# A graph update on one core: scatters one group later, seven gather columns on the sync engine, flags for two groups at once

## The chip, the cores and the metric

The kernel runs on one core of a Trainium2 chip. The metric is the device time of one execution in microseconds, taken as the median of several executions. Profiles are of one execution each; times inside them count from its first instruction.

## The reference

`x` is 100000 nodes of 128 features (float32), `src` and `dst` are 25000 edges, sorted by `dst`.

```python
edge_input = jnp.concatenate([x[src], x[dst]], axis=-1)
h = jax.nn.relu(edge_input @ msg_w1 + msg_b1)
message = h @ msg_w2 + msg_b2
messages = jax.ops.segment_sum(message, dst, num_segments=x.shape[0])
u = jax.nn.relu(jnp.concatenate([x, messages], axis=-1) @ upd_w1 + upd_b1)
out = layernorm(x + u @ upd_w2 + upd_b2)
```

## The kernel before, in words

The nodes are cut into 49 groups of 2048 (16 rows in each of 128 partitions), the padded edges into 49 groups of 512 (four columns of 128). Step t (50 of them) computes node tile t as if it received no message, and edge group t - 1: the two ends of each edge are turned by TensorE (PE), go through the message layers, VectorE (DVE) runs a scan along the edges that sums the messages of one destination (it multiplies the running sum with a flag from `same`, 1 where the edge has the same destination as the one before), and the result row of the destination is computed from that sum. ScalarE (ACT) copies, applies relu and normalises most rows; DVE normalises the rest.

All output rows are first stored from the node tiles by the sync engine (SP), and the rows of destinations that have edges are then overwritten by scatters of GpSimd (POOL). The order therefore has to be: store of the node tile, then scatter of the edge group.

POOL's list is written out by hand. For each group g it issues up to eight indirect DMAs that gather rows of x (four columns for `src_x`, four for `dst_x`, L871), and then, from g = LATE on, `scatter_group(g - LATE)`, four indirect DMAs into `out` (L897). The last LATE groups are scattered behind the loop. `scatter_group(g)` waits until DVE has normalised tile g + 1 (`dve_normed`), and at L913 for the landing of SP's store of node tile g + 1 (`z_stored`). It then loads a number (L902) and branches on it (L918). The gather buffers hold AHEAD = 8 groups; a gather waits for the turn (`turned`) or the residual (`z_done`) of the group seven before its own.

SP's list runs over t. Iteration t loads x for step t + 3 (`load_x`, L263, 1 MB), loads the flags of group t + 2 (`load_same`, L269, one row of DRAM spread over 128 partitions), gathers rows one by one (L290), and stores node tile t - 2 (`store`, L283, 1 MB; tile 0 in two parts at L280) when ACT and DVE have normalised it (L273, L274). The rows relieve POOL: for each group in BY_ROW the last of the four `src` columns, 128 rows, is fetched by SP over six iterations in parts of 24, 20, 24, 20, 20 and 20 rows (`BY_ROW_STEPS`), beginning six iterations ahead of the group's number. In each iteration one instruction (TENSOR_LOAD, L286) loads the part's row numbers from SBUF into SP's registers. The last group's 40 real edges of its last column go the same way, in iterations 42 to 45. BY_ROW is 8, 14, 20, 26, 32, 38: in these groups POOL issues seven gathers instead of eight, and in the last group six.

Of the kernel before, what the change touches and what calls it, by code (L numbers as in the profile page):

```python
# [13 lines left out]
P = 128  # L14
QUAD = 4
# [3 lines left out]
EDGES = W  # L19
NQ = ROWS // QUAD  # L20
RING = 4
AHEAD = 8
LATE = 6
EPS = 1e-5
BLOCKS = ROWS + QUAD

# [3 lines left out]
BY_ROW_STEPS = (24, 20, 24, 20, 20, 20)  # L30
BY_ROW_LAST = 42
# [5 lines left out]
SRC, DST, NEXT = 0, 1, 2  # L37


def gnn_resnorm(nc, x, src, dst, msg_w1, msg_b1, msg_w2, msg_b2, upd_w1, upd_b1, upd_w2, upd_b2, out):  # L40
    N, D = x.shape
    E = src.shape[0]
    GROUPS = -(-N // NODES)
# [4 lines left out]
    COLS = E_PAD // P  # L48
# [7 lines left out]
    SPLIT = 10  # L56
    REST_ROWS = E - P * (COLS - 1)
    assert 0 < REST_ROWS <= 2 * BY_ROW_STEPS[1] and sum(BY_ROW_STEPS) == P
    BY_ROW = [g for g in range(AHEAD, GROUPS - 2 * len(BY_ROW_STEPS) + 2, len(BY_ROW_STEPS))]
    assert BY_ROW[-1] <= BY_ROW_LAST and BY_ROW_LAST + 4 < GROUPS - 1  # L60
    assert E % SPLIT == 0 and N < FAR

# [4 lines left out]
    goes_on = nc.dram_tensor("goes_on", [E_PAD], BF16).ap()  # L67
# [5 lines left out]
    def has_nodes(t):  # L73
        return 0 <= t < GROUPS
# [4 lines left out]
    def by_row(g, what):  # L79

        return g in BY_ROW and what == "src" or g == GROUPS - 1

# [3 lines left out]
    turn_place, out_place = {}, {}  # L86
# [9 lines left out]
    with ExitStack() as ctx:  # L96
        def sb(name, shape, dt=F32):
            return ctx.enter_context(nc.sbuf_tensor(name, shape, dt))

        def sem(name):  # L100
            return ctx.enter_context(nc.semaphore(name))

        def sems(name, n):
            return [sem(f"{name}{q}") for q in range(n)]
# [27 lines left out]
        same = sb("same", [P, RING, W], BF16)  # L132
        src_x = sb("src_x", [P, AHEAD, QUAD, P])
        dst_x = sb("dst_x", [P, AHEAD, QUAD, P])
# [32 lines left out]
        def early(tile, q, n, dt):  # L167
# [22 lines left out]
        set_pe, set_act = sem("set_pe"), sem("set_act")  # L190
        lists_f, lists_turned, tables_made, flags_made = (
            sem(n) for n in ("lists_f", "lists_turned", "tables_made", "flags_made"))
        x_in, z_stored, same_in = sems("x_in", RING), sems("z_stored", RING), sems("same_in", RING)
        all_in, falls_made, falls_max, falls_added, unsorted_made = (
            sem(n) for n in ("all_in", "falls_made", "falls_max", "falls_added", "unsorted_made"))
        numbers_made, part_in, part_ready, compared, counted, places_made, placed = (
# [9 lines left out]
        src_by_row, rest_by_row = sems("src_by_row", 2), sem("rest_by_row")  # L206
        turned, turn_copied = sem("turned"), sem("turn_copied")
        low_made, weights_high, weights_low = sem("low_made"), sem("weights_high"), sem("weights_low")
        pre_done, u_done = sem("pre_done"), sem("u_done")
        out_done, z_done, stats_done = sem("out_done"), sem("z_done"), sem("stats_done")  # L210
        h_pre, h_done, m_pre, m_done = (sem(n) for n in ("h_pre", "h_done", "m_pre", "m_done"))
        sum_done, edge_pre_ps, edge_pre_done, edge_u_done = (
            sem(n) for n in ("sum_done", "edge_pre_ps", "edge_pre_done", "edge_u_done"))
        std_done, scale_done, shift_done = (sem(n) for n in ("std_done", "scale_done", "shift_done"))
        act_normed, dve_normed = sem("act_normed"), sem("dve_normed")
        back_in, back_out = sem("back_in"), sem("back_out")

        def first_node(g):
            return 0 if g == 0 else NODES * g - SHORT

        def wait(eng, s, value):
            if value > 0:
                eng.wait_ge(s, value)
# [24 lines left out]
        def src_gathered_to(g):  # L248
            return gathered(g) - 16 * sum(by_row(k, "src") for k in range(g % AHEAD, g + 1, AHEAD))
# [7 lines left out]
        def _(sp):  # L257
            def load_x(t):
                q = t % RING
                if t >= RING:  # L260
                    sp.wait_ge(z_done, out_place[t - RING, 3] + 1)
                rows = x[first_node(t):first_node(t) + NODES, :].rearrange("(p j) f -> p j f", j=ROWS)
                sp.dma_start(node_x[:, q], rows).then_inc(x_in[q], 16)  # L263

            def load_same(g):
                q = g % RING
                wait(sp, sum_done, g - RING + 1)
                row = goes_on[EDGES * g:EDGES * (g + 1)].rearrange("(a w) -> a w", a=1).partition_broadcast(P)
                sp.dma_start(same[:, q, :], row).then_inc(same_in[q], 16)  # L269

            def store(t):
                q = t % RING
                sp.wait_ge(act_normed, t + 1)  # L273
                sp.wait_ge(dve_normed, t + 1)  # L274
                if t == 0:

                    full = (NODES - SHORT) // ROWS
                    for a, b in ((0, full // 8 * 8), (full // 8 * 8, full)):
                        rows = out[a * ROWS:b * ROWS, :].rearrange("(p j) f -> p j f", j=ROWS)
                        sp.dma_start(rows, node_z[a:b, q]).then_inc(z_stored[q], 16)  # L280
                    return
                rows = out[first_node(t):first_node(t) + NODES, :].rearrange("(p j) f -> p j f", j=ROWS)
                sp.dma_start(rows, node_z[:, q]).then_inc(z_stored[q], 16)  # L283

            def rows_by_row(to, c, what, first, n, done):
                _, index = nc.values_load_multi_w_load_instructions(  # L286
                    list_rows[c % P:c % P + 1, c // P, what, first:first + n], engines=[mybir.EngineType.SP],
                    min_val=0, max_val=N - 1, skip_runtime_bounds_check_because="it is the number of a row of x")
                for p in range(n):
                    sp.dma_start(to[first + p:first + p + 1, :], x[bass.ds(index[p], 1), :]).then_inc(done, 16)  # L290

            def gather_by_row(t):
                for k, g in enumerate(BY_ROW):
                    part = t - (g - len(BY_ROW_STEPS))
                    if 0 <= part < len(BY_ROW_STEPS):
                        if part == 0:

                            sp.wait_ge(turned, turn_place[g - AHEAD + 1, "src"] + 1)
                        rows_by_row(src_x[:, g % AHEAD, QUAD - 1, :], QUAD * g + QUAD - 1, SRC,
                                    sum(BY_ROW_STEPS[:part]), BY_ROW_STEPS[part], src_by_row[k % 2])  # L300
                part, g = t - BY_ROW_LAST, GROUPS - 1
                if 0 <= part < 4:
                    if part == 0:
                        sp.wait_ge(turned, turn_place[g - AHEAD + 1, "src"] + 1)
                    if part == 2:
                        sp.wait_ge(z_done, out_place[g - AHEAD + 1, "edge"] + 1)
                    to, what = (src_x, SRC) if part < 2 else (dst_x, DST)
                    half = REST_ROWS // 2
                    rows_by_row(to[:, g % AHEAD, QUAD - 1, :], COLS - 1, what, part % 2 * half,
                                REST_ROWS - half if part % 2 else half, rest_by_row)  # L310

            def lists(name):
                return name.rearrange("(a b) -> a b", a=SPLIT)
# [22 lines left out]
            for what, array in ((SRC, src_pad[0:E_PAD]), (DST, dst_pad[1:1 + E_PAD]), (NEXT, dst_pad[2:2 + E_PAD])):  # L336
                rows = array.rearrange("(c p) -> c p", p=P)
# [16 lines left out]
                sp.dma_start(last_dst[:, :], dst_pad[1:E_PAD + 1].rearrange("(a g w) -> a g w", a=1, w=EDGES)[:, :, EDGES - 1]).then_inc(last_dst_in, 16)  # L354
            sp.wait_ge(goes_on_out, 16)
            load_same(0)
            load_same(1)
            load_x(2)
            sp.wait_ge(lists_in, 16 * 6)
            for t in range(STEPS + 2):  # L360
                if has_nodes(t + 3):
                    load_x(t + 3)
                if 2 <= t + 2 < GROUPS:
                    load_same(t + 2)
                gather_by_row(t)
                if has_nodes(t - 2):
                    store(t - 2)
            for q in range(RING):
# [3 lines left out]
        def _(pe):  # L372
            def turn(t, what):
                place = turn_place[t, what]
                bank = place % 2
                if what == "src":
# [4 lines left out]
                    pe.wait_ge(src_gathered[q], src_gathered_to(t - 1))  # L381
                    if t - 1 in BY_ROW:
                        k = BY_ROW.index(t - 1)
                        pe.wait_ge(src_by_row[k % 2], 16 * P * (k // 2 + 1))
# [263 lines left out]
        def _(dve):  # L648
# [60 lines left out]
            def sum_edges(t):  # L709
                g = t - 1  # L710
                dve.wait_ge(m_done, t)
                dve.wait_ge(same_in[g % RING], 16 * (g // RING + 1))
                wait(dve, sum_done, g)
                dve.tensor_tensor_scan(summed[:, t % 2, :], same[:, g % RING, :], edge_m[:, :],  # L714
                                       0.0 if g == 0 else summed[:, (t - 1) % 2, W - 1:W],
                                       ALU.mult, ALU.add).then_inc(sum_done, 1)
# [131 lines left out]
            for k in range(3):  # L848
                part = b_row[:, k:k + 1, :]
                if k:  # L850
                    dve.wait_ge(rest_made, k)
                for j in range(QUAD):
                    c = dve.tensor_copy(b_split[:, k, j:j + 1, :], part)
# [14 lines left out]
        def _(pool):  # L868
# [17 lines left out]
            def gather_dst(g):  # L886
                q = g % AHEAD
                if g < FIRST:
                    pool.wait_ge(first_in[2 * g + 1], 16)
                if g >= AHEAD:  # L890
                    pool.wait_ge(z_done, out_place[g - AHEAD + 1, "edge"] + 1)
                gather_rows(dst_x[:, q], dst_first if g < FIRST else dst_t, QUAD * g, dst_gathered[q],
                            QUAD - by_row(g, "dst"))
# [89 lines left out]
            for g in range(GROUPS):  # L983
                if g:
                    gather_src(g)
                gather_dst(g)
                if g >= LATE:
                    scatter_group(g - LATE)
            for g in range(GROUPS - LATE, GROUPS):
                scatter_group(g)  # L990
# [45 lines left out]
```

## Time and profile before

| | us |
|---|---|
| median of 3 executions | 756.14 (755.45 to 756.33) |
| the profiled execution | 754.14 |
| its span, first to last instruction | 752.5 |
| busy: PE, DVE, ACT, POOL | 699.6, 686.9, 653.1, 568.5 |
| mean granted clock of TensorE | 0.979 of full speed |

The span is what the trace covers; the profiled execution's own time is 1.6 us longer. Busy time is the sum of the durations that the profile reports for an engine's instructions. For POOL's indirect DMAs this is the issue alone: what happens from then to the landing is on the DMA engines. SP has no busy time of its own; its instructions appear as those of a queue (SPq), and POOL's sequencer as POOLq.

### The profile page before, as it was taken

The numbers are of one execution on the slowest core, as the hardware profiler recorded it, in microseconds if no ns is written. First come the engines' busy times: TensorE is split into PE (matmuls) and PEld (weight loads), VectorE is DVE, ScalarE is ACT, GpSimd is POOL, SyncE is SP. The second block draws the span as 40 slices with busy tenths as digits, with TensorE's granted clock in tenths as the row PEclk, the third lists the DMA queues.
The fourth block names the chain that finished last, engine by engine and source line by source line (L and its number), as shares of the span: only waits on it lengthen the run. The fifth ranks groups of instructions, "written<-read, shape, count | busy, mean of one in ns | idle before, by whom it ended". The sixth has DMA issues, their size and how long they took to land.

```text
span 752.5 us, 17330 instructions
## 1 busy us (share of the span) xinstructions
PE 699.6 (93%) x4521; PEld 581.8 (77%) x4521; DVE 686.9 (91%) x1505; ACT 653.1 (87%) x1429; POOL 568.5 (76%) x591
## 2 busy tenths in 40 slices
PE   2999999999999999999999999999999989799930
PEld 1788888888888888888888888888888878688720
DVE  4799999999999999999999999999999989699940
ACT  1699999999999999999999999999999989699860
POOL 6777677777777777777777777777777777777776
PEclk9999999999999999999999999999999999999975
DMA  6847656655755675575576466566659655554341
GB/s 163 290 132 223 217 174 234 215 178 196 242 192 169 210 234 184 180 250 197 172 247 210 171 217 241 171 212 209 208 175 367 212 188 189 174 177 149 119 159 41
DMA packets 46260, 148.41 MB, mean 197 GB/s; under 512 B 15536, under 2 KB 24274, under 8 KB 33619
## 3 DMA queue, kind: packets, MB, share of 16 engines
q1 hardware_dynamic: 25489, 110.80, 41.8%
q0 software_dynamic: 18560, 36.49, 15.7%
q8 instruction: 37, 0.61, 0.3%
q14 instruction: 62, 0.51, 0.2%
q10 hardware_dynamic: 2112, 0.01, 0.2%
HBM read 84.71 MB, written 64.30 MB: 198 GB/s over the span
## 4 chain that ended last, share of the span: by engine, by line
PE 74%; POOL 15%; issue 7%; DMA 2%; POOLq 1%; DVE 1%; SPq 0%; ACT 0%; ACTq 0%
PE out_ps L438 23%; PE turned_ps L398 14%; POOL out L897 6%; PE pre_ps L406 6%; PE out_ps L425 6%; PE pre_ps L403 5%; PE pre_ps L404 5%; POOL src_x L871 5%; PE edge_ps L457 4%; POOL dst_x L871 4%; PE edge_ps L403 4%; PE edge_ps L406 4%; PE edge_ps L404 4%; DMA dst_x<-in_x,dst_t 1%; DMA list_rows<-dst_pad 1%
## 5 line engine op out<-in xcount | busy, mean ns | idle before, releaser
L568 ACT ACTIVATE node_z<-node_z,shift,scale 128x128 f32<-128x128 f32 x735 | 303.0, 487 | 0.0
L897 POOL DMA_INDIRECT out<-edge_z,out_t x196 | 195.9, 999 | 62.1 <-issue 61.2
L871 POOL DMA_INDIRECT dst_x<-in_x,dst_t x187 | 179.4, 959 | 57.0 <-issue 54.6
L871 POOL DMA_INDIRECT src_x<-in_x,src_t x181 | 176.4, 975 | 55.2 <-issue 50.0
L438 PEld LDWEIGHTS out_ps<-w_out,node_u 128*128 128x128 f32 x1568 | 207.6, 193 | 6.9 <-ACT node_u L550 0.7
L438 PE MATMUL out_ps<-w_out,node_u 128*128 128x128 f32 x1568 | 207.7, 276 | 0.1
L675 DVE BATCH_NORM_STATS2 stats<-node_z 128x6 f32<-128x256 f32 x392 | 149.7, 424 | 1.8
L654 DVE TENSOR_TENSOR node_xT<-turned_ps,node_xT 128x512 fp32r<-128x512 f32 x196 | 134.4, 686 | 9.5 <-ACT node_xT L542 3.3
L670 DVE TENSOR_TENSOR node_z<-out_ps,node_x 128x512 f32<-128x512 f32 x196 | 133.4, 680 | 4.8 <-PE out_ps L438 4.2
L550 ACT ACTIVATE node_u<-pre_ps,b_u 128x512 f32<-128x512 f32 x196 | 133.6, 682 | 3.7 <-PE pre_ps L406 3.3
L542 ACT ACTIVATE node_xT<-turned_ps 128x512 fp32r<-128x512 f32 x196 | 114.8, 586 | 8.1 <-PE turned_ps L398 8.1
L398 PE MATMUL turned_ps<-ident,node_x 128*128 128x128 f32 x784 | 118.1, 274 | 0.0
L403 PE MATMUL pre_ps<-node_xT,upd_parts 128*128 128x512 f32 x196 | 114.1, 582 | 0.0
L398 PEld LDWEIGHTS turned_ps<-ident,node_x 128*128 128x128 f32 x784 | 96.8, 141 | 16.6
L425 PE MATMUL out_ps<-b_parts,ones 128*128 128x512 bf16 x245 | 94.2, 384 | 0.0
L406 PE MATMUL pre_ps<-node_xT,upd_parts 128*128 128x512 f32 x196 | 82.6, 421 | 0.2 <-DVE node_xT L654 0.2
L404 PE MATMUL pre_ps<-node_xT,upd_parts 128*128 128x512 f32 x196 | 77.1, 393 | 0.0
L714 DVE TENSOR_TENSOR_SCAN summed<-same,summed,edge_m 128x512 f32<-128x512 bf16 x48 | 61.0, 1271 | 2.1 <-ACT edge_m L580 2.1
L556 ACT ACTIVATE edge_u<-edge_pre,b_u 128x512 f32<-128x512 f32 x49 | 35.5, 724 | 30.9 <-DVE edge_pre L722 30.9
L695 DVE TENSOR_SCALAR edge_z<-edge_z,scale,shift 128x128 f32<-128x128 f32 x196 | 61.8, 390 | 0.0
L438 PE MATMUL out_ps<-w_out,edge_u 128*128 128x128 f32 x392 | 52.9, 279 | 4.1 <-ACT edge_u L556 4.1
L406 PEld LDWEIGHTS pre_ps<-node_xT,upd_parts 128*128 128x128 f32 x196 | 36.9, 188 | 23.6 <-DVE node_xT L654 17.1
(95 smaller groups left out, 966.6 us busy)
## 6 DMA issues: line engine op xcount, KB each, us to landing
node_x<-in_x SPq DMA_DIRECT2D x49, 1024.0 KB
out<-node_z SPq DMA_DIRECT2D x48, 1024.0 KB, 5.1
src_x<-in_x SPq DMA_DIRECT2D x808, 0.5 KB
same<-goes_on SPq DMA_DIRECT2D x49, 128.0 KB
out<-edge_z,out_t POOLq DMA_INDIRECT x196
dst_x<-in_x,dst_t POOLq DMA_INDIRECT x187
src_x<-in_x,src_t POOLq DMA_INDIRECT x181
out<-node_z SPq DMA_DIRECT2D x1, 832.0 KB
```

What stands on the lines that cost most here:

```text
L398: c = pe.transpose(turned_ps[:, bank, j * P:(j + 1) * P], rows[:, q, first + j, :], ident[:, :])
L403: pe.matmul(to, weight[LOW], xT[:, HIGH, :], start=start, stop=False)
L404: pe.matmul(to, weight[HIGH], xT[:, HIGH, :], start=False, stop=False)
L406: return pe.matmul(to, weight[HIGH], xT[:, LOW, :], start=False, stop=stop)
L425: pe.matmul(out_ps[:, place % 2, :], ones[:, :], b_parts[:, :], start=True, stop=False, skip_group_check=True)
L438: y = pe.matmul(out_ps[:, bank, j * P:(j + 1) * P], u[:, j * P:(j + 1) * P], w_out[:, :], start=False, stop=(j == QUAD - 1), skip_group_ch ...
L550: act.activation(node_u[:, k % 2, :], pre_ps[:, k % 2, :], ACT.Relu, bias=b_u[:, :]).then_inc(u_done, 1)
L568: scaled = act.activation(z, z, ACT.Identity, bias=shift[:, t % 2, b:b + 1], scale=scale[:, t % 2, b:b + 1])
L654: dve.tensor_tensor(to[:, LOW, :], turned_ps[:, place % 2, :], to[:, HIGH, :], ALU.subtract).then_inc(low_made, 1)
L675: s = dve.bn_stats(stats[:, t % 2, b0 + j:b0 + j + 2, :].rearrange("p b s -> p (b s)"), z[:, j:j + 2, :].rearrange("p b f -> p f b"))
L871: pool.indirect_dma_start(to[:, j, :], None, x[:, :], bass.IndirectOffsetOnAxis(ap=index[:, c + j:c + j + 1], axis=0)).then_inc(done, 16)
L897: pool.indirect_dma_start(out[:, :], bass.IndirectOffsetOnAxis(ap=index[:, j:j + 1], axis=0), rows[:, j, :], None, bounds_check=N - 1, oob ...
```

## The change

The scatters stand seven groups behind the gathers (LATE). BY_ROW starts at 6 and becomes 6, 12, 18, 24, 30, 36, 42: seven columns are fetched by SP, and it has rows to fetch in iterations 0 to 45 without a break. The flags are loaded for two groups in one DMA, in every second iteration. The row numbers for iteration t + 1 are loaded in iteration t, behind the wait for the normalised tile and in front of its store.

```diff
-LATE = 6
+LATE = 7
...
-    BY_ROW = [g for g in range(AHEAD, GROUPS - 2 * len(BY_ROW_STEPS) + 2, len(BY_ROW_STEPS))]
+    BY_ROW = [g for g in range(len(BY_ROW_STEPS), BY_ROW_LAST + 1, len(BY_ROW_STEPS))]
...
             def load_same(g):
-                q = g % RING
-                wait(sp, sum_done, g - RING + 1)
-                row = goes_on[EDGES * g:EDGES * (g + 1)].rearrange("(a w) -> a w", a=1).partition_broadcast(P)
-                sp.dma_start(same[:, q, :], row).then_inc(same_in[q], 16)
+                q, n = g % RING, min(2, GROUPS - g)
+                wait(sp, sum_done, g - RING + 2)
+                row = goes_on[EDGES * g:EDGES * (g + n)].rearrange("(a w) -> a w", a=1).partition_broadcast(P)
+                sp.dma_start(same[:, q:q + n, :].rearrange("p g w -> p (g w)"), row).then_inc(same_in[q // 2], 16)
+
+            def normed(t):
+                sp.wait_ge(act_normed, t + 1)
+                sp.wait_ge(dve_normed, t + 1)
 
             def store(t):
                 q = t % RING
-                sp.wait_ge(act_normed, t + 1)
-                sp.wait_ge(dve_normed, t + 1)
...
-            def rows_by_row(to, c, what, first, n, done):
+            def load_numbers(c, what, first, n):
                 _, index = nc.values_load_multi_w_load_instructions(
                     list_rows[c % P:c % P + 1, c // P, what, first:first + n], engines=[mybir.EngineType.SP],
                     min_val=0, max_val=N - 1, skip_runtime_bounds_check_because="it is the number of a row of x")
-                for p in range(n):
-                    sp.dma_start(to[first + p:first + p + 1, :], x[bass.ds(index[p], 1), :]).then_inc(done, 16)
-
-            def gather_by_row(t):
+                return index
+
+            def rows_by_row(to, index, first, done):
+                for p, i in enumerate(index):
+                    sp.dma_start(to[first + p:first + p + 1, :], x[bass.ds(i, 1), :]).then_inc(done, 16)
+
+            def numbers_of(t):
+
                 for k, g in enumerate(BY_ROW):
                     part = t - (g - len(BY_ROW_STEPS))
                     if 0 <= part < len(BY_ROW_STEPS):
...
+                        first = sum(BY_ROW_STEPS[:part])
+                        index = load_numbers(QUAD * g + QUAD - 1, SRC, first, BY_ROW_STEPS[part])
+                        return src_x[:, g % AHEAD, QUAD - 1, :], index, first, src_by_row[k % 2], g if part == 0 else None, "src"
...
+            def gather_by_row(rows):
+                if rows is None:
+                    return
+                to, index, first, done, new, name = rows
+                if new is not None and new >= AHEAD and name == "src":
+
+                    sp.wait_ge(turned, turn_place[new - AHEAD + 1, "src"] + 1)
+                if new is not None and name == "dst":
+                    sp.wait_ge(z_done, out_place[new - AHEAD + 1, "edge"] + 1)
+                rows_by_row(to, index, first, done)
...
             load_same(0)
-            load_same(1)
             load_x(2)
             sp.wait_ge(lists_in, 16 * 6)
+            rows = numbers_of(0)
             for t in range(STEPS + 2):
                 if has_nodes(t + 3):
                     load_x(t + 3)
-                if 2 <= t + 2 < GROUPS:
-                    load_same(t + 2)
-                gather_by_row(t)
+                if (t + 1) % 2 == 0 and 2 <= t + 1 < GROUPS:
+                    load_same(t + 1)
+                gather_by_row(rows)
+                if has_nodes(t - 2):
+                    normed(t - 2)
+                rows = numbers_of(t + 1)
                 if has_nodes(t - 2):
                     store(t - 2)
```

The semaphores `same_in` become two instead of four, and DVE's scan waits on `same_in[g % RING // 2]`.

## Rows read from the trace of the kernel before

**Rows 1.** The page: busy us, share and count of each engine; the chain by engine.
```profile
PE 699.6 (93%) x4521; PEld 581.8 (77%) x4521; DVE 686.9 (91%) x1505; ACT 653.1 (87%) x1429; POOL 568.5 (76%) x591
...
PE 74%; POOL 15%; issue 7%; DMA 2%; POOLq 1%; DVE 1%; SPq 0%; ACT 0%; ACTq 0%
```

**Rows 2.** Groups of POOL: line, op, tiles, count | busy, mean ns | idle, releasers.
```profile
L897 POOL DMA_INDIRECT out<-edge_z,out_t x196 | 195.9, 999 | 62.1 <-issue 61.2 <-DMA out<-edge_z,out_t 0.6 <-DVE edge_z L695 0.3
L871 POOL DMA_INDIRECT dst_x<-in_x,dst_t x187 | 179.4, 959 | 57.0 <-issue 54.6 <-DVE node_z L670 1.8 <-DMA out<-node_z 0.3
L871 POOL DMA_INDIRECT src_x<-in_x,src_t x181 | 176.4, 975 | 55.2 <-issue 50.0 <-PE turned_ps L398 4.0 <-DMA out<-node_z 0.9
```

**Rows 3.** Timeline of POOL, first scatters: start, us, instruction [idle before <-releaser].
```profile
77.43 1.00 POOL L897 DMA_INDIRECT out<-edge_z,out_t  x1 [2.61 <-issue]
...
82.58 1.37 POOL L871 DMA_INDIRECT src_x<-in_x,src_t  x1 [0.30 <-issue]
...
89.27 0.94 POOL L871 DMA_INDIRECT dst_x<-in_x,dst_t  x1 [0.30 <-issue]
...
93.01 1.00 POOL L897 DMA_INDIRECT out<-edge_z,out_t  x1 [0.31 <-issue]
```

**Rows 4.** Timeline of POOL, its last instruction.
```profile
749.24 0.97 POOL L897 DMA_INDIRECT out<-edge_z,out_t  x1 [0.30 <-issue]
```

**Rows 5.** The chain in order of time: the same piece of PE, 26 steps apart.
```profile
170.20 0.89 PE out_ps L438 x8
...
536.96 0.89 PE out_ps L438 x8
```

**Rows 6.** Waits of PE from 560 to 752 us: total, times, longest.
```profile
PE turned_ps L398 <- DMA dst_x<-in_x,dst_t: 6.3, 4, 3.8
```

**Rows 7.** Timeline of DVE, its last group.
```profile
729.95 1.17 DVE L695 TENSOR_SCALAR edge_z<-edge_z,scale,shift 128x128 f32<-128x128 f32 x4
```

**Rows 8.** Stores of SP (L283), who waited, landing; of 70.2 alone; POOL's L913.
```profile
L283 SPq DMA_DIRECT2D out<-node_z x48: 332/373/1342, 70.2 to 728.9; - x48
...
  POOL out L897: 2.6, 1
...
  DVE node_z L670: 0.5, 1
...
DMA to landing us min/median/max: 4.0/5.1/11.4
...
DMA to landing us min/median/max: 5.9/5.9/5.9
...
L913 POOLq EVENT_SEMAPHORE  x1: 43/43/43, 76.1 to 76.1; - x1
```

**Rows 9.** Timeline of SP's queue, 24 to 71 us: start, us, instruction.
```profile
24.23 0.80 SPq L269 DMA_DIRECT2D same<-goes_on  x2
25.07 0.92 SPq L263 DMA_DIRECT2D node_x<-in_x  x2
...
45.49 10.20 SPq L290 DMA_DIRECT2D src_x<-in_x  x24
55.80 0.65 SPq L280 DMA_DIRECT2D out<-node_z  x2
...
62.00 8.14 SPq L290 DMA_DIRECT2D src_x<-in_x  x20
70.23 0.37 SPq L283 DMA_DIRECT2D out<-node_z  x1
```

**Rows 10.** SP's loads of row numbers and flags, whole run; two loads alone: ns min/median/max.
```profile
L286 SPq TENSOR_LOAD <-list_rows x40: 1387/3339/4092, 43.7 to 658.8; - x40
...
L286 SPq TENSOR_LOAD <-list_rows x1: 1633/1633/1633, 43.7 to 43.7; - x1
...
L286 SPq TENSOR_LOAD <-list_rows x1: 1387/1387/1387, 608.7 to 608.7; - x1
...
L269 SPq DMA_DIRECT2D same<-goes_on x49: 323/906/1920, 24.2 to 670.1; - x49
```

**Rows 11.** Timeline of SP's queue, from the end of the rows of group 38.
```profile
563.24 0.37 SPq L283 DMA_DIRECT2D out<-node_z  x1
...
607.85 0.33 SPq L263 DMA_DIRECT2D node_x<-in_x  x1
608.22 0.43 SPq L269 DMA_DIRECT2D same<-goes_on  x1
```

More of the change, by code:

```diff
@@ L192, in gnn_resnorm @@
             sem(n) for n in ("lists_f", "lists_turned", "tables_made", "flags_made"))
-        x_in, z_stored, same_in = sems("x_in", RING), sems("z_stored", RING), sems("same_in", RING)
+        x_in, z_stored, same_in = sems("x_in", RING), sems("z_stored", RING), sems("same_in", RING // 2)
         all_in, falls_made, falls_max, falls_added, unsorted_made = (
@@ L295, in gather_by_row @@
                     if 0 <= part < len(BY_ROW_STEPS):
[L296 to L300, printed above, removed]
+                        first = sum(BY_ROW_STEPS[:part])
+                        index = load_numbers(QUAD * g + QUAD - 1, SRC, first, BY_ROW_STEPS[part])
+                        return src_x[:, g % AHEAD, QUAD - 1, :], index, first, src_by_row[k % 2], g if part == 0 else None, "src"
                 part, g = t - BY_ROW_LAST, GROUPS - 1
                 if 0 <= part < 4:
[L303 to L307, printed above, removed]
-                    half = REST_ROWS // 2
-                    rows_by_row(to[:, g % AHEAD, QUAD - 1, :], COLS - 1, what, part % 2 * half,
-                                REST_ROWS - half if part % 2 else half, rest_by_row)
+                    half = REST_ROWS // 2
+                    to, what, name = (src_x, SRC, "src") if part < 2 else (dst_x, DST, "dst")
+                    index = load_numbers(COLS - 1, what, part % 2 * half, REST_ROWS - half if part % 2 else half)
+                    return to[:, g % AHEAD, QUAD - 1, :], index, part % 2 * half, rest_by_row, g if part % 2 == 0 else None, name
+                return None
+            def gather_by_row(rows):
[7 more added lines that the diff above has]
+                rows_by_row(to, index, first, done)
             def lists(name):
@@ L711, in sum_edges @@
                 dve.wait_ge(m_done, t)
-                dve.wait_ge(same_in[g % RING], 16 * (g // RING + 1))
+                dve.wait_ge(same_in[g % RING // 2], 16 * (g // RING + 1))
                 wait(dve, sum_done, g)
```

## The prediction

> **What bounds the kernel now.** I read the page's busy table first. It points at TensorE: PE is busy 93% of the span, VectorE 91%, ScalarE 87%, GpSimd (POOL) only 76% [rows 1]. But the chain that ended last gives POOL 15% and "issue" 7%, and an issue share belongs to an engine that waits for nothing shown. So next the groups of instructions for POOL: its indirect DMAs (196 scatters and 187 + 181 gathers, and the 16 gathers of the first two groups, 580 in all) have 0.30 us of idle in front of nearly every one, booked to "issue" [rows 2]. The timeline of POOL settles what that idle is: starts follow each other every 1.25 us (gather) or 1.28 us (scatter), the reported 0.94 or 0.97 us plus a gap of 0.30 us that never varies [rows 3, 4]. A gap that never varies is the engine's own cost, not a wait, including the 4.0 us that are booked to PE's turns, which are such gaps too. The last scatter starts at 749.24 and ends at 750.21, 2.3 us ahead of the end of the span. The first scatter, at 77.43, is the 57th of the 580 (seven groups of eight gathers stand before it), so (749.24 - 77.43) / 523 = 1.285 us is what one DMA takes over the whole run. I find one true hole: 2.61 us in front of the first scatter at 77.43, 2.31 us more than the regular gap [rows 3].
>
> So POOL is the serial bound from 77 to 750 us, and PE is not: in the middle PE advances a step every (536.96 - 170.20) / 26 = 14.11 us [rows 5], while POOL needs 12 x 1.285 = 15.4 us for a group of twelve DMAs and 14.1 for one of eleven (every sixth group). POOL starts far ahead and lets PE catch up; late in the run PE stands waiting for gathers, 6.3 us in all [rows 6]. Compute is over at 729.95 + 1.17 = 731.1 [rows 7], and POOL still has 19 us of scatters to issue that nothing holds back. The end moves only if POOL issues fewer DMAs or loses its hole.
>
> A rule of the Trainium skill speaks against this reading. Perfetto Trace Analysis, "Identifying the Most-Contended Engine", has you rank engines by occupancy, which for GpSimd it takes as a fair measure, and improve the highest first. By it POOL at 76% has a quarter in hand and the change is worth 0; by start-to-start spacing POOL is full and it is worth what follows. The spacing is what the rows show, and it decides here.
>
> **The change part by part.**
>
> *Seven columns by SP instead of six.* BY_ROW was 8, 14, ..., 38 and becomes 6, 12, ..., 42. POOL issues one gather less: -1.25 us, by the start spacing of gathers [rows 3]. Since 8 to 48 held six of the columns and still does, the one that goes is in group 6, ahead of the first scatter.
>
> *Scatters seven groups behind.* The number of POOL instructions is the same; their order is not. The first scatter now stands behind the gathers of group 7. POOL gets there at 77.43 - 2.31 (no hole) - 1.25 (group 6 has seven gathers) + 10.43 (group 7, from 82.58 to 93.01 before) = 84.3 us. What it waited for was the store of node tile 1: SP's store issued at 70.23 [rows 9] landed 5.9 us later at 76.1, the moment at which POOL's sequencer passed the semaphore of L913, and the DMA began 1.3 us after that; the profile books those 2.6 us to this store [rows 8]. At the next scatters the sequencer runs ahead, so these 1.3 us are covered. If the store of tile 1 lands by 84.3 - 1.3 = 83.0, the hole is gone: -2.31 us. After it the stream is the same list of DMAs less group 7's, so POOL ends at 84.3 + (750.21 - 77.43) - 10.43 = 746.66, 3.55 us earlier.
>
> *What SP does to that store.* This is the doubtful step. SP now issues rows from t = 0 on: two more blocks of 24 and 20 ahead of what it did before, and each block keeps SP for 10.20 or 8.14 us [rows 9]. All its stores shift later at the start. I add up from 24.23 to the store of tile 1: three loads of flags (0.4, 0.9, 0.9), five of x at 0.46, rows 10.20 + 8.14 + 10.20 + 8.14 = 36.7, the first store 0.65, five loads of row numbers, and gaps between them of 0.05 to 0.15. Only the number loads are unclear. In the trace the TENSOR_LOAD takes 1.63 us (24 numbers) and 1.39 us (20) when SP had nothing queued just before it, but 3.34 us in the median, where it follows a block of rows, a store, a load of x and the flags [rows 10]. The 1.39 us load at 608.7 also has a load of x and the flags directly in front of it, but no rows and no store [rows 11]. So what slows it is in the rows or in the store, and the change moves it from behind the store to ahead of it while it stays behind the rows. The flags' issue speaks for the large transfers as what fills the queue: 0.91 us in the median, where it is third behind a store and a load of x, and 0.43 in front of that short load [rows 10, 11]. The rows themselves are issued at an even 0.41 to 0.43 us, as SP's own register work would give. I take the short value as nearer, and keep 3.34 as the other end. With the short ones the loads are 7.4 us, the store of tile 1 is issued at about 74.9 (before: 70.2), lands at 80.8, and POOL could start at 82.1, with 2.2 us to spare. So I cost the shift at 0; each microsecond beyond those 2.2 comes back into the hole, one for one.
>
> The page Runtime: NRT & Kernel Launch of the Trainium skill ("Instruction fetch mechanics") puts such a register load at about 200 ns a register even in bulk. By that, an estimate, 24 numbers would be 4.8 us; the row has 1.63, so the rate does not hold for this load from SBUF. If it did, the five loads would come to 21.6 us, and the store would be 14 us later.
>
> *Later scatters.* Each waits for the next tile's store. Before, the second scatter began at 93.01 [rows 3]. Now it comes at 84.3 + 5.15 + 10.43 = 99.9, and by the same addition (a store, a load of x, 8.14 us of rows, 1.5 of numbers) SP's store of tile 2 is issued near 86 and lands near 92, 7 us ahead of what it must hold up. PE's steps are shorter than POOL's groups, so the margin grows from there. 0.
>
> *SP's pace.* Before, 34 iterations with rows took (563.24 - 70.23) / 34 = 14.50 us, over PE's 14.11; SP fell behind [rows 9, 11]. Flags for two groups save half an issue of 0.91 us, 0.45 an iteration, which alone gives 14.05; short number loads up to 1.9 more. So SP holds PE's pace even with rows up to t = 45. VectorE waited 0.5 us in all for a store [rows 8]; if SP's early lag made it wait a microsecond or two, PE would hand that to nobody: POOL ends last.
>
> *Gathers come earlier.* From the first scatter on, a gather is issued one block of four scatters (5.1 us) plus 3.55 us sooner. Those 8.7 us exceed the longest wait of PE for a gather, 3.8 [rows 6], so the 6.3 us go. It shortens compute, not the end. What is late next: the last eight scatters wait for the last store, issued at 728.9 before [rows 8]. Scatter 47 would begin at 736.8 and needs it landed by 735.5. With the 6.3 us gone it is issued at 722.6 and lands 4.0 to 11.4 later [rows 8], 734.0 at the latest. No wait.
>
> *Sum.* -1.25 - 2.31 + 0 = -3.55 us (rounded). Span 752.5 to 748.9; the profiled execution 754.14 to 750.6. That execution lay 2.0 us under the median of 756.14; carrying the difference over gives **752.6 us**, -0.47%.
>
> **The rivals.**
>
> *Number loads stay long, store 1 comes late (slower).* With 3.34 us five times (16.7 for 7.4) SP is 9.3 us later: store at 84.2, landed 90.1, POOL from 91.4, a hole of 7.1 us where 2.31 was. End +3.55: 759.7. It decides from the point where the loads average 1.93 us and eats all of the gain at 2.6 us. For it: 3.34 is the usual value here. Against: at least one of the loads (the first) has no rows before it, and the load no longer follows the store and x. Full price 7%; a part of it, a wait of 2 to 5 us and a time of 754.6 to 757.6, 16%.
>
> *The hole is not the store's.* If 2.3 us were the cost of POOL's first scatter or first branch, it moves along: only -1.25, 754.9, no measurable change. Against: semaphore and landing agree to 0.1 us [rows 8, 9]. 7%.
>
> *PE binds after all (the change does nothing).* Were POOL's gaps coverable, the end would follow compute and stay at 756.1. Against: compute is over 19 us before the end. 4%.
>
> **How the numbers follow.** The forecast, hole gone or under 2 us of it back, has 66%. About 0.2% (1.5 us) is what a measurement of this kernel can tell from no change. Faster than that: the forecast and a trifle of the partial case, 0.68. Same: partial wait, the hole elsewhere, PE binding, 0.25. Slower: 0.07. The range runs from 751.6 (POOL's occasional 1.2 to 1.7 us DMAs a few fewer) to 755.8, which takes in the smaller half of the partial waits and the case of -1.25.
>
> **What would show it.** Right: POOL has 579 indirect DMAs; the first scatter starts near 84.3 with a gap of 0.30; SP's store of tile 1 near 75 and its TENSOR_LOADs near 1.5 us; PE's wait for dst_x gone; last scatter at about 745.7. Wrong: a wait in front of an L897, above all the first, booked to out<-node_z; TENSOR_LOADs of 3 us; the last scatters waiting for the last store.

## The result and the profile after

The changed kernel takes 750.14 us in the median of six executions (749.68 to 751.4), the kernel before 756.2: a ratio of 0.9922, 95% interval 0.9907 to 0.9937, so 4.8 to 7.0 us less. 752.6 was forecast with a range down to 751.6. The direction was right, the size too small: 3.55 us were counted, 6.1 measured, which is below the range. The profiled execution took 750.11 us, its span is 748.5; 750.6 and 748.9 had been worked out for it. So between the two profiled executions the sum is off by 0.5 us, and against the median by 2.5.

The busy row, the chain by engine and POOL's groups of the changed kernel, which answer to [rows 1, 2]:

```profile
PE 699.1 (93%) x4521; PEld 581.6 (78%) x4521; DVE 686.5 (92%) x1505; ACT 653.1 (87%) x1429; POOL 567.2 (76%) x590
...
PE 89%; POOL 5%; issue 3%; DMA 1%; DVE 1%; SPq 1%; POOLq 0%; ACT 0%
...
L913 POOL DMA_INDIRECT out<-edge_z,out_t x196 | 195.2, 996 | 59.8 <-issue 57.3 <-DMA out<-edge_z,out_t 0.9 <-DVE edge_z L711 0.9
L887 POOL DMA_INDIRECT dst_x<-in_x,dst_t x187 | 179.4, 959 | 57.0 <-issue 54.6 <-DVE node_z L686 2.1 <-DVE edge_z L711 0.3
L887 POOL DMA_INDIRECT src_x<-in_x,src_t x180 | 175.1, 973 | 54.9 <-issue 50.0 <-PE turned_ps L414 4.6 <-DMA out<-node_z 0.3
```

One gather is gone (180 for 181), and the idle in front of the 196 scatters is 59.8 us for 62.1: what is left is 196 times 0.305, no hole. The chain now names PE for 89%, and still POOL sets the end; the chain leaves POOL for PE at a gather at 682.45 us whose idle is the regular 0.30, booked to PE's turn. Its shares are a poor guide here.

POOL's timeline at the first scatter and at its last instruction, against [rows 3, 4]:

```profile
83.11 1.29 POOL L887 DMA_INDIRECT dst_x<-in_x,dst_t  x1 [0.30 <-issue]
84.70 1.00 POOL L913 DMA_INDIRECT out<-edge_z,out_t  x1 [0.30 <-issue]
...
745.15 0.97 POOL L913 DMA_INDIRECT out<-edge_z,out_t  x1 [0.30 <-issue]
```

84.3 and 745.7 were forecast. SP's queue at the start, its loads of numbers, and POOL's sequencer at the first scatter (L929 is the wait that was L913), against [rows 8, 9, 10]:

```profile
26.02 0.32 SPq L270 DMA_DIRECT2D same<-goes_on  x1
26.39 2.55 SPq L263 DMA_DIRECT2D node_x<-in_x  x2
29.15 10.18 SPq L296 DMA_DIRECT2D src_x<-in_x  x24
...
78.16 0.37 SPq L286 DMA_DIRECT2D out<-node_z  x1
...
L289 SPq TENSOR_LOAD <-list_rows x46: 1379/1454/1882, 26.9 to 644.7; - x46
...
L929 POOLq EVENT_SEMAPHORE  x1: 43/43/43, 83.2 to 83.2; - x1
```

The loads take 1.45 us in the median where they took 3.34: the short value was right. The store of tile 1 is issued at 78.2, not 74.9; 1.8 us of the difference is that SP came to the flags at 26.0 instead of 24.2. POOL's sequencer passed at 83.2 and its DMA began at 84.7: the hole is gone with 0.2 us to spare.

Late in the run, PE's waits for gathers of [rows 6] are not in the list any more, and DVE's last group ends 6.9 us sooner than in [rows 7]:

```profile
PE out_ps L454 <- ACT edge_u L572: 3.1, 2, 1.9
PE edge_ps L419 <- ACT dst_xT L558: 2.1, 1, 2.1
PE edge_ps L473 <- ACT edge_h L591: 0.8, 1, 0.8
```

```profile
723.13 1.11 DVE L711 TENSOR_SCALAR edge_z<-edge_z,scale,shift 128x128 f32<-128x128 f32 x4
```

### The profile page after: what moved, and what is told of

Read it like the earlier page. It is cut to its first block, busy times and chain, and to the rows that moved or that the text cites. A ratio compares the mean times of both kernels' runs of the same rounds, so it can differ in the third digit from the quotient of the medians.

```text
span 748.5 us, 17696 instructions
## 1 busy us (share of the span) xinstructions
PE 699.1 (93%) x4521; PEld 581.6 (78%) x4521; DVE 686.5 (92%) x1505; ACT 653.1 (87%) x1429; POOL 567.2 (76%) x590
## 4 chain that ended last, share of the span: by engine, by line
PE 89%; POOL 5%; issue 3%; DMA 1%; DVE 1%; SPq 1%; POOLq 0%; ACT 0%
PE out_ps L454 28%; PE turned_ps L414 17%; PE pre_ps L422 7%; PE out_ps L441 7%; PE pre_ps L419 6%; PE pre_ps L420 6%; PE edge_ps L473 5%; PE edge_ps L422 4%; PE edge_ps L419 4%; PE edge_ps L420 4%; POOL out L913 4%; POOL src_x L887 1%; DMA b_row<-in_L_gnn_upd_b 1%; POOL dst_x L887 1%; POOLq L918 0%
## 5 line engine op out<-in xcount | busy, mean ns | idle before, releaser
L913 POOL DMA_INDIRECT out<-edge_z,out_t x196 | 195.2, 996 | 59.8 <-issue 57.3
```

Source lines behind the costliest of these rows:

```text
L913: pool.indirect_dma_start(out[:, :], bass.IndirectOffsetOnAxis(ap=index[:, j:j + 1], axis=0), rows[:, j, :], None, bounds_check=N - 1, oob ...
```

## The experiments

From all of them but eight_cols I read three numbers from POOL's timeline: the hole (idle in front of its DMAs beyond 0.31 us each, from 9 us on), the excess (what its 580 or 579 DMAs take over 0.945 us for a gather and 0.97 for a scatter), and what is left of the execution's time without the two.

| execution traced | time, us | hole | excess | rest |
|---|---|---|---|---|
| before, profiled | 754.14 | 2.32 | 13.84 | 738.0 |
| before_again | 755.88 | 2.17 | 15.77 | 737.9 |
| before_look3 | 754.86 | 2.38 | 14.48 | 738.0 |
| before_look4 | 756.30 | 2.29 | 16.13 | 737.9 |
| before_look5 | 756.85 | 2.31 | 16.74 | 737.8 |
| before_look6 | 756.12 | 2.25 | 16.06 | 737.8 |
| late7_only | 752.10 | 0 | 14.32 | 737.8 |
| late7_then_6 | 754.35 | 0.04 | 16.26 | 738.1 |
| late6_then_7 | 756.57 | 3.53 | 15.15 | 737.9 |
| before_psum | 748.23 | 4.11 | 6.14 | 738.0 |
| after, profiled | 750.11 | 0.01 | 13.32 | 736.8 |
| after_again | 750.63 | 0.01 | 14.03 | 736.6 |
| after_late8 | 750.83 | 0.02 | 14.08 | 736.7 |
| numbers_behind | 752.48 | 0.02 | 15.69 | 736.8 |
| sp_only | 762.07 | 8.14 | 17.10 | 736.8 |
| no_scan | 743.97 | 0.04 | 7.13 | 736.8 |
| after_psum | 744.45 | 0.04 | 8.43 | 736.0 |

The excess is summed from durations printed to 0.01 us. The rest is 737.9 us for 580 DMAs, within 0.2, and 736.8 for 579, within 0.2 but for the last row. That row is rounding: many gathers of after_psum print as 0.95 instead of 0.94 us. From the trace's nanoseconds its excess is 8.1 and its rest 736.3, and the other kernels with 579 DMAs have rests of 736.2 to 736.4. Apart from its holes POOL issues without a break from 9 us to the end in every one of these kernels, and one gather less is worth 1.15 us.

**before_again** is the kernel before, unchanged; no diff.

> The kernel before, unchanged, to see where its executions spread. Theory A (the hole in front of the first scatter varies from execution to execution, and the profiled one of 754.14 us had a small one): an execution near 756 us shows a gap of about 4 to 5 us in front of the first L897, and the stretch from there to the last scatter stays at about 672 us. Rival B (POOL's indirect DMAs run slower all along in a typical execution): the gap stays at 2.6 us and the stretch from the first to the last scatter is 2 us longer, 674.

756.04 us median (ten executions, 754.71 to 757.63). The traced one took 755.88 us. Its hole was no larger than before, in two pieces, 1.30 and 0.88 us:

```profile
77.15 1.00 POOL L897 DMA_INDIRECT out<-edge_z,out_t  x1 [1.60 <-issue]
...
93.34 1.07 POOL L897 DMA_INDIRECT out<-edge_z,out_t  x1 [1.18 <-issue]
...
750.95 0.97 POOL L897 DMA_INDIRECT out<-edge_z,out_t  x1 [0.30 <-issue]
```

From the first scatter to the last it took 673.8 us against 671.8. Of these 2.0 us, 0.9 are the second piece of the hole, which lies in this stretch; the rest is rival B, POOL's DMAs themselves run longer. Over the whole run their excess is 1.9 us larger, the hole is not. Theory A fell.

**late7_only**, the distance alone:

```diff
-LATE = 6
+LATE = 7
```

> Only the scatters' distance is changed, 7 for 6; six columns, flags one by one, numbers behind them as before. First scatter without a hole at 74.82 + 0.30 + 10.43 = 85.5 us in both theories. Theory A: 751.8 us in every execution, about 4.4 us under the median of before. Rival B: 2.3 us under the median of before, 753.9.

750.9 us (four executions), ratio 0.9926, interval 0.991 to 0.9943: the distance alone gives 5.4 us, nearly all of the change. The first scatter came at 86.83 without a hole. From 560 us on PE waited 0.4 us for a gather instead of 6.3:

```profile
PE turned_ps L398 <- DMA dst_x<-in_x,dst_t: 0.4, 1, 0.4
```

Its traced execution, the slowest of the four at 752.1 us, lies 3.6 us under the mean of the traces of the kernel before: 2.3 of hole and 1.2 of excess. The other three took 750.7 to 751.0 and were not traced.

**sp_only**, all but the distance:

```diff
-LATE = 7
+LATE = 6
```

> All of the change except the distance, which stays 6: seven columns, flags for two groups, numbers in front of the store. If the store of tile 1 holds the first scatter, SP's later store (78.2 us in the changed kernel) now costs: landed near 84, first scatter near 85.4 instead of 74.2, a hole of 11 us, and the end near 761 us, 5 us slower than before. If the hole were POOL's own cost, the first scatter comes near 76.8 and the time is about 753 to 755, faster than before by the one gather.

760.29 us, ratio 1.0044, interval 1.0029 to 1.0059: slower than before. Its first scatter, and SP's store that it waits for:

```profile
83.44 1.98 POOL L913 DMA_INDIRECT out<-edge_z,out_t  x1 [8.42 <-issue]
...
77.27 0.37 SPq L286 DMA_DIRECT2D out<-node_z  x1
```

The hole is 8.1 us, not the 11 expected, as the store came 0.9 us sooner than in the changed kernel and POOL 1.1 us later than reckoned. It follows SP's store, so it is the store's and not POOL's own. SP's new work, taken alone, costs more than its column gives; the distance is what makes room for it.

**after_again**, the changed kernel; no diff.

> The changed kernel, unchanged, on the same chip. Theory A: 749.7 to 750.7 us, with little spread, because POOL meets no wait; first scatter near 84.7. Rival B: the same spread of 1 us or more as the kernel before.

750.57 us (749.68 to 750.64), ratio 0.9919. The ten timed executions of the changed kernel span 1.7 us, the ten of before_again 2.9.

**late7_then_6** and **late6_then_7** split the distance in time, on the kernel before. Of the first (in the second 6 and 7 are exchanged):

```diff
-                if g >= LATE:
-                    scatter_group(g - LATE)
-            for g in range(GROUPS - LATE, GROUPS):
+                while scattered_to < g + 1 - (7 if g < 16 else 6):
+                    scatter_group(scattered_to)
+                    scattered_to += 1
+            for g in range(scattered_to, GROUPS):
```

> The kernel before with scatters seven groups behind up to group 15 and six behind from group 16 on (two scatter groups follow the gathers of group 16). Nothing else is changed. Theory A, all that the distance gives is the start (no waits for the stores of tiles 1 to 3): 750.9 us, as with 7 throughout. Rival B, part of the 5.4 us comes late in the run, where a distance of 6 makes PE wait for gathers and some of POOL's DMAs take 1.4 to 1.9 us: 752 to 753 us, with such DMAs back behind 560 us.

> The mirror image: six groups behind up to group 15, seven from 16 on. Theory A: the hole and its spread stay, the gain is gone: 756.3 us. Rival B: 754 to 755 us, since the late share of the gain is kept; PE shows no wait for a gather.

752.36 us (interval of the ratio 0.9921 to 0.9965) and 756.62 us (0.999 to 1.0027). With 6 throughout it is 756.3, with 7 throughout 750.9. Going back to 6 from group 16 on costs 1.5 us in the medians, which the noise does not separate from nothing. Its trace, of the slowest of seven executions (754.35 us), has PE's waits for gathers back, and long DMAs at 635, 652, 680 and 695 us:

```profile
PE turned_ps L398 <- DMA dst_x<-in_x,dst_t: 6.5, 6, 2.7
```

That is B. But going to 7 late gives nothing when the start keeps its hole: 756.6 us, not 754 to 755. Its traced execution had a hole of 3.5 us and PE still waited 3.7 us for gathers: POOL, behind from the start, was late for PE all the same. So the two parts of the gain are not independent. My reading is that what decides is how far POOL is ahead of PE late in the run; no run varies that alone.

**after_late8**, one group more:

```diff
-LATE = 7
+LATE = 8
```

> The changed kernel with scatters eight groups behind. In the changed kernel POOL's sequencer passed the semaphore of the first scatter at 83.2 us for a DMA at 84.7: nearly no margin. If that margin fails in some executions, eight groups give 750.0 us or a little less and the smallest spread. If it does not, the time is that of the changed kernel, 750.3 us. A wait of VectorE for a scatter of the ring of eight buffers would show as a loss; the trace of the changed kernel gives it a step of room.

750.29 us. The thin margin of 0.2 us at the first scatter costs the changed kernel nothing that shows.

**numbers_behind**, the row numbers loaded where they were before:

```diff
-                gather_by_row(rows)
+                gather_by_row(numbers_of(t))
                 if has_nodes(t - 2):
                     normed(t - 2)
-                rows = numbers_of(t + 1)
```

> The changed kernel with the row numbers loaded where the kernel before loads them, behind the store, the load of x and the flags. My reading of the prediction: TENSOR_LOAD is 3.3 us again in the median instead of 1.45, the store of tile 1 goes from 78.2 to about 81.5 us, the first scatter waits until about 87.8, and the time is about 753.5 us. Rival: the loads were short because of the flags for two groups; then they stay near 1.5 us and the time stays at 750.3.

The loads were long again, 3.7 us in the median:

```profile
L289 SPq TENSOR_LOAD <-list_rows x46: 1439/3694/4939, 25.7 to 662.8; - x46
```

but the time stayed at 750.66 (interval 0.9907 to 0.996). The store of tile 1 was issued at 75.3, earlier than with the loads in front of it, and the first scatter had no hole. So the place of the loads sets their length and not the time of the kernel. I had priced it with three microseconds of hole. The traced execution is the slowest of the five, 752.48 us, and shows where its time went: though the distance is 7, PE waited 2.2 us for gathers behind 560 us, and the excess there is 4.8 us.

**before_look3 to before_look6** are the kernel before again, one traced execution each.

> The kernel before, unchanged, one more execution. In ten traces the device time is 737.9 us (580 indirect DMAs; 736.8 with 579) plus the holes in front of scatters plus what POOL's DMAs take over 0.945 us (gathers) and 0.97 us (scatters), to 0.2 us. Theory: the same sum holds here. If this execution is near 756 or above, holes and excess come to 18 us or more.

> As before_look3: the same sum of 737.9 us, holes and excess. The two terms differ from execution to execution: holes 2.2 to 4 us, excess 13.8 to 16 us.

> The kernel before once more. Its traced executions so far took 754.1 to 756.3 us, mean 755.3, while the timed ones have a median of 756.3 and reach 759. If an execution above 756.5 is caught: theory, hole stays at 2.2 to 2.4 us and the excess of POOL's DMAs is over 16.3; rival, the hole is over 3 us. In both, 737.9 us plus the two is the device time.

> The kernel before once more, as before_look5: above 756.5 us the excess is over 16.3 (theory) or the hole is over 3 us (rival), and 737.9 us plus the two is the device time.

754.86, 756.30, 756.85 and 756.12 us. The sum of the table holds in all four. The slowest has a hole of 2.31 us and an excess of 16.74. Over the six traced executions of the kernel before the hole is 2.2 to 2.4 us, always; the excess is 13.8 to 16.7, mean 15.5. I had read the one with the smallest. In the changed kernel it is 13.3 and 14.0. The difference sits behind 560 us: 3.3 to 5.5 us there before (mean 4.6), 3.0 and 2.9 after. The other traces of kernels with this scan fall in the same two groups: where PE waited 2.2 us or more for gathers behind 560 us (late7_then_6, late6_then_7, sp_only, numbers_behind) it is 4.0 to 5.0 us, where it waited 0.4 us or not at all (late7_only, after_late8) 3.1 and 2.8. The length of the wait does not set the excess: before_look3 waited 7.2 us and has the 3.3.

What the long DMAs have in common is on VectorE's timeline. Two of before_look5, with the scans (L714) that run at the same time, and one of the changed kernel:

```profile
653.37 1.27 DVE L714 TENSOR_TENSOR_SCAN summed<-same,summed,edge_m 128x512 f32<-128x512 bf16 x1
...
653.68 1.70 POOL L871 DMA_INDIRECT dst_x<-in_x,dst_t  x1 [0.30 <-issue]
...
696.63 1.26 DVE L714 TENSOR_TENSOR_SCAN summed<-same,summed,edge_m 128x512 f32<-128x512 bf16 x1
...
696.76 1.89 POOL L871 DMA_INDIRECT src_x<-in_x,src_t  x1 [0.30 <-issue]
```

```profile
689.09 1.27 DVE L730 TENSOR_TENSOR_SCAN summed<-same,summed,edge_m 128x512 f32<-128x512 bf16 x1
...
690.03 1.08 POOL L887 DMA_INDIRECT dst_x<-in_x,dst_t  x1 [0.30 <-issue]
```

A DMA that starts 0.31 us into the scan takes 0.76 too long, one that starts 0.13 in 0.95, one that starts 0.94 in 0.14: start and excess add up to 1.07 to 1.08 each time, and over all traces to 1.03 to 1.13. POOL is held to a nearly fixed point, about 1.08 us behind the scan's start. In undisturbed stretches nearly all scans meet a DMA that starts 0.7 to 1.0 us behind theirs (47 of 49 in the changed kernel), which costs 0.1 to 0.35. Where PE has waited for gathers, DMAs start 0.1 to 0.6 us behind the scan's start and lose 0.5 to 1.0. The same happens at the start of the run, near 41 and 56 us, in both kernels.

The traces also suggest why 0.7 to 1.0 is usual. In the changed kernel POOL issues exactly 11 DMAs from each scan to the next, 506 over 46 scans from 54 to 703 us, and the scans are 14.11 us apart: 1.283 us for a DMA. A held DMA ends at nearly the same distance behind its scan, so the 11th after it meets the next scan near the same place again, early by what POOL would have gained on PE. In before_psum (below), where the scan holds nothing, that start moves 0.06 to 0.17 us earlier from scan to scan, from 0.72 to 0.03 us between 97 and 182 us. So in the undisturbed stretch the scans keep POOL in step with PE; a stall of PE breaks the step, and the next scan can hold a DMA for up to 1.0 us. No run tests this reading by itself.

**no_scan**, on the changed kernel:

```diff
-                dve.tensor_tensor_scan(summed[:, t % 2, :], same[:, g % RING, :], edge_m[:, :],
-                                       0.0 if g == 0 else summed[:, (t - 1) % 2, W - 1:W],
-                                       ALU.mult, ALU.add).then_inc(sum_done, 1)
+                dve.tensor_tensor(summed[:, t % 2, :], same[:, g % RING, :], edge_m[:, :], ALU.mult).then_inc(sum_done, 1)
```

> The changed kernel with VectorE's scan (1.27 us) replaced by a multiplication of the same two tiles, so that nothing is summed along the edges. VectorE is off the path that sets the end. Theory: a POOL DMA that starts while a scan runs is held until about 1.08 us after the scan's start, 8.1 us in all 49 scans of the changed kernel; without scans the excess falls from 13.3 to 6 to 9 us (less if the multiplication, 0.7 us, holds POOL too) and the time from 750.3 to 743 to 746 us. Rival: the long DMAs coincide with scans by chance; then nothing changes, 750.3 us.

743.39 us (ratio 0.9823, interval 0.9798 to 0.9848); the sums along the edges are left out of this kernel's result. VectorE's instructions reach POOL, although nobody waits for them at the end. The multiplication, which also reads two tiles in SBUF, holds POOL too:

```profile
55.07 0.67 DVE L730 TENSOR_TENSOR summed<-same,edge_m 128x512 f32<-128x512 bf16 x1
...
55.20 1.36 POOL L885 DMA_INDIRECT src_x<-in_x,src_t  x1 [0.30 <-issue]
```

Five DMAs start 0.13 to 0.53 us behind a multiplication's start. They lose 0.41 to 0.03 us, and start and excess add up to 0.54 to 0.57 us each time; the four that start later lose nothing. So the hold is not peculiar to the scan.

**eight_cols**, on the changed kernel:

```diff
-LATE = 7
+LATE = 8
...
-BY_ROW_STEPS = (24, 20, 24, 20, 20, 20)
+BY_ROW_STEPS = (26, 26, 26, 25, 25)
```

> The changed kernel with the scatters eight groups behind and eight columns by SP (parts of 26, 26, 26, 25 and 25 rows over five iterations, groups 5, 10, ..., 40). POOL issues 578 indirect DMAs. SP's iteration is 10.9 us of rows, 1.45 of numbers, about 1.4 of large transfers and flags, 14.0 in all against PE's 14.1, so it should just hold. Theory: one gather less, 1.2 us, 749.1 us. Rival: SP is now the slower one, its stores come late, VectorE and PE wait for them or POOL's scatters do: 751 us or more.

865.36 us, ratio 1.145. SP's loads of 25 and 26 numbers:

```profile
L289 SPq TENSOR_LOAD <-list_rows x44: 1403/5260/5803, 24.8 to 769.0; - x44
```

5.26 us in the median for 25 or 26 numbers where 20 or 24 in the same place took 1.45. SP's iteration grew past PE's step, its stores came late, and both VectorE (104.6 us) and POOL waited for them. POOL's holes come to 102.6 us: 162.4 us of idle stand in front of its 196 scatters, where 0.305 each would be 59.8.

```profile
L913 POOL DMA_INDIRECT out<-edge_z,out_t x196 | 193.0, 985 | 162.4 <-issue 157.2
```

The rival was right about what follows and far off in size. Why the load is so long is open.

**before_psum** and **after_psum**, the same edit on both kernels:

```diff
-        edge_m = sb("edge_m", [P, W])
...
-                wait(pe, m_done, t - 1)
+                wait(pe, sum_done, t - 1)
...
-                act.activation(edge_m[:, :], edge_ps[:, 1, :], ACT.Identity, bias=b_fold[:, :]).then_inc(m_done, 1)
+                act.activation(edge_ps[:, 1, :], edge_ps[:, 1, :], ACT.Identity, bias=b_fold[:, :]).then_inc(m_done, 1)
...
-                dve.tensor_tensor_scan(summed[:, t % 2, :], same[:, g % RING, :], edge_m[:, :],
+                dve.tensor_tensor_scan(summed[:, t % 2, :], same[:, g % RING, :], edge_ps[:, 1, :],
```

PE's next message matmul now has to wait for the scan, which reads the PSUM tile that it overwrites.

> The kernel before, with the messages (edge_m) kept in PSUM, written in place by ScalarE, so that VectorE's scan has one input in SBUF and one in PSUM instead of two in SBUF. Theory: the scan then no longer holds POOL's DMAs, as the additions with one input in PSUM do not; the excess falls from 14 to 16 us to 5 to 7, the hole of 2.3 stays, and the time is 737.9 + 2.3 + 5.5 = 745.7 us. Rival: any scan holds POOL; then 756.3 us as before.

> The changed kernel with the same move of edge_m to PSUM. Theory: 736.8 + 5.3 = 742.1 us, and the changed kernel's lead over the kernel before shrinks from 6.1 us to the two terms of the prediction, hole and gather, 3.5 us, since the rest of the lead was POOL held by scans. Rival: 750.3 us, and a lead of 6 us, if scans hold POOL wherever their input lies; or 742 us and a lead that is still 6 us, if the rest of the lead has another cause.

749.2 us (ratio 0.9907, interval 0.9891 to 0.9922) and 744.08 us (0.9837, interval 0.982 to 0.9854). The scan takes as long as ever, and POOL's DMAs pass it untouched. A scan of before_psum with the DMA that starts 0.26 us behind it, and the first scatter of that kernel:

```profile
647.58 1.26 DVE L713 TENSOR_TENSOR_SCAN summed<-same,summed,edge_ps 128x512 f32<-128x512 bf16 x1
...
647.84 0.94 POOL L870 DMA_INDIRECT dst_x<-in_x,dst_t  x1 [0.31 <-issue]
...
78.88 1.00 POOL L896 DMA_INDIRECT out<-edge_z,out_t  x1 [4.40 <-issue]
```

In both kernels the largest excess of a DMA that starts during a scan is 0.05 us. So it is the scan's second input in SBUF that holds POOL.

before_psum missed its 745.7 us by 3.5. In the traced execution, the fastest of the six, the excess is 6.1 us (5.5 expected), but the hole is 4.1 us instead of 2.3. Against the mean of the six traces of the kernel before, POOL reaches the first scatter 1.0 us sooner (74.8 for 75.8 us), and the store lets it begin 0.9 later (78.9 for 77.9). That explains 1.8 us; the traced execution is 1.0 us faster than the median, which no trace explains.

The lead did not shrink to 3.5 us, it is 5.1 in the medians. The two traced executions are 3.8 us apart: 4.1 of hole and 1.1 for the gather, less 1.4 us by which after_psum's excess is the larger (8.1 for 6.7 from the nanoseconds). With equal excess it would be 5.2, near what the medians show. after_psum, 12.1 us under the kernel before and 6 under the changed one, is the version that beats both.

## Why the prediction missed

*What bounds the kernel.* Right. POOL's serial list sets the end; 17 traces give base + hole + excess. What the prediction did not see is that its 1.285 us for a DMA holds 0.1 to 0.35 us of excess for nearly every scan. By the Trainium skill's rule of ranking engines by occupancy (Perfetto Trace Analysis, "Identifying the Most-Contended Engine") POOL would have had nothing to gain; its busy share is 76% before and after, and the time fell with its list.

*One gather less, 1.25 us.* Right, 1.15 measured.

*The hole belongs to the store of tile 1, 2.31 us.* Right: 2.2 to 2.4 us in six traces, and sp_only moves it with the store.

*SP's store comes late, costed at 0.* Right in result, with some luck. The store was issued 3.3 us later than reckoned, which alone is more than the 2.2 us to spare; it was passed 5.0 us after its issue instead of 5.9, and POOL came 0.4 us later, so 0.2 us were left. The short number loads were read rightly, but they mattered less than I thought (numbers_behind).

*Gathers come earlier: "It shortens compute, not the end."* This is the step that failed. PE's 6.3 us of waits did go, and they cost nothing directly. But in the kernel before they shift VectorE's scans against POOL's DMAs, and a DMA that starts early in a scan is held. Excess behind 560 us fell from 4.6 us in the mean to 3.0, 1.6 us that I had at zero; the lower end of the range had up to 1 us for fewer long DMAs, without a cause. That the scan's SBUF input holds these DMAs is shown by before_psum. That long DMAs appear late where PE waits and vanish where it doesn't rests on the grouping of the traces, late7_then_6 against late7_only among them, one trace each. Why the starts otherwise fall at 0.7 to 1.0 us is a reading of the traces that no run tests.

*"Carrying the difference over."* The second fault. The profiled execution was 2.0 us faster than the median, and I took that as an offset common to both kernels. It was less excess, 13.8 us where six traces have 15.5 in the mean. Of the 1.7 us between them about 0.8 lie behind 560 us, in the part that the change removes, and 0.9 ahead of it. The changed kernel's profiled execution lies at its median. That 750.6 came within 0.5 us of it was luck: the one execution read had little of the excess that the sum left out.

In figures, from traced executions: hole 2.3, gather 1.15, excess 15.5 to 13.7, 1.8: 5.2 us (the means of time differ by 755.7 - 750.4 = 5.3). The timed medians differ by 6.1, with an interval of 4.8 to 7.0; the remaining 0.8 us is within what the runs can tell.

Behind this stands a rule of the Trainium skill. SBUF — State Buffer, "Who interferes with whom", says that a VectorE instruction with two SBUF inputs contends with a GpSimd instruction that reads SBUF, as its second input comes through a shared read interface. The traces agree: up to 1.0 us lost with both inputs in SBUF, at most 0.05 with one in PSUM. The same page of the Trainium skill ("SBUF: two separate sides") has whichever starts first keep the shared pair for the whole instruction; here the DMA is held to about 1.08 us of the scan's 1.27 and 0.56 us of the multiplication's 0.68.

## What to carry to other kernels

Before you add up a gain for an engine that issues without a break, look at the spread of its instructions' durations, not only at its gaps, and ask which neighbour each long one overlaps: a change that moves another engine's stalls moves these overlaps too. Trace the kernel more than once; when one execution lies 2 us from the median, find the term that differs before you carry the offset over. When GpSimd's indirect DMAs are the bound, try a VectorE instruction that reads two SBUF tiles with one of them in PSUM, and see what the next wait in front of POOL's list does: in before_psum it took back part of the gain.

## What the runs showed that was not expected

- 49 scans of 1.27 us on an engine that is done 24 us before the end cost the end 6 to 7 us: 750.1 against 744.1 us with the scan's input moved, 743.4 with the scan replaced.
- A load of row numbers into SP's registers takes 1.45 us directly behind 20 or 24 row transfers, 3.3 to 3.7 us behind them and two or three large ones, and 5.26 us in the median when it loads 25 or 26 numbers.
- A faster engine in front of a fixed wait only waits longer: before_psum has 8 to 11 us less excess than the traces of the kernel before and gives 1.8 us back in its hole, half of it because the wait also ended later.
